# Making the keys of a graph attention's second layer inside the first layer's collecting stage

## The edit

`next_keys` is gone. In layer 0, `soften_collect` takes the steps in reversed order (the lists of sources, local destinations, blocks and scores are turned round first; layer 1 does this too), and from its fourth half on it makes one node block of layer 1's K per half, three halves behind that block's place in the order. The last blocks follow the loop. Wk and Wq of layer 1 are split at the start of the collecting loop, Wv and Ws at the start of layer 1's scoring. In `first_keys` the low parts of Wv and Ws move from GpSimd to VectorE, K has four output buffers instead of two, and the list work sits between other blocks.

```diff
@@ soften_collect
-                gather_rows(nc, k, pool, k.v_d, rows, index, TURNS - 1, first_index,
+                nc.gpsimd.tensor_copy(src_up[:], flip(k.src_t[:, 0:STEPS].rearrange("p s t -> p (s t)"))).then_inc(sources_turned, 1)
+                pool.wait_ge(sources_turned, 1)
+                gather_rows(nc, k, pool, k.v_d, rows, src_up[:], index, TURNS - 1, first_index,
...
+                def blocks_in(half, turn):
+                    if not isinstance(half, int) or half < HALVES - READY:
+                        load_when_free(half + READY, (turn + READY) % TURNS)
+                    store_xt(half - 4, turn % 2)
+                    if not isinstance(half, int) or half > 4:
+                        store_k(half - 5, (turn + 1) % 2)
+                    load_skip(half - 2)
...
+                def turn(j):
+                    pe.wait_ge(x_ready, j + 1)
+                    pe.wait_ge(lo_ready, j + 1)
+                    for c in range(KC):
+                        last = nc.tensor.transpose(xt_ps[:, c * P:(c + 1) * P], x[:, c * P:(c + 1) * P], k.ident[:])
+                    last.then_inc(x_turned, 1)
+                def key_product(j, u, items):
+                    for i in items:
+                        if i == 0:
+                            pe.wait_ge(lo_ready, j + 2)
+                            wait_from(pe, k_taken, j - 1)
+                        c, m = (KC, 0) if i == SIDE - 1 else (i // 3, i % 3)
+                        last = side_product(nc, out_ps[u], xt[:, u], w_k, k.bias[KEY_BIAS, :], k.ones[KEY_BIAS, :].bitcast(F32R), c, m)
+                        if i == SIDE - 1:
+                            last.then_inc(product, 1)
...
                         last.then_inc(summed, 1)
+                        if products[h]:
+                            key_product(2 * it + h - 4, h, range(2 * (s % HALF), min(2 * (s % HALF) + 2, SIDE)))
+                        if turns[h] and s % HALF == 5:
+                            turn(2 * it + h - READY)
+                if not more:
+                    with pe.Fori(0, LOOPS) as it:
+                        body(it, (False, False), (False, False))
+                else:
+                    body(0, (False, False), (False, False))
+                    body(1, (False, True), (False, False))
+                    body(2, (True, True), (True, True))
+                    with pe.Fori(3, LOOPS) as it:
+                        body(it, (True, True), (True, True))
+                    key_product(BLOCKS - 2, 0, range(SIDE))
+                    turn(BLOCKS - 1)
+                    key_product(BLOCKS - 1, 1, range(SIDE))
...
+                def assemble(j, own, part):
+                    sums_at, total = (block_sums(own)[:, at] for at in (slice(0, C), slice(C, AGG)))
+                    if part == 0:
+                        v.tensor_scalar(inv[:], total, 1e-16, None, ALU.add).then_inc(x_steps, 1)
...
+                        if at == 4 and not (last and h == 1):
+                            place_e(2 * it + h + 1, 1 - h)
...
+                        if blocks[h]:
+                            j = 2 * it + h - READY
+                            if at == 1:
+                                dve.wait_ge(added, HALF * (2 * it + h) + SUMS)
+                                own = node_block(dve, j)
+                                assemble(j, own, 0)
+                            if at in (2, 3):
+                                assemble(j, own, at - 1)
+                            if at == 7:
+                                low_part(j, 1 - h)
...
+                        if highs[h] and at == 0:
+                            high_part(half - 4, h, 16 * (it - 2))
+                        if takes[h] and at == 2:
+                            take_k(half - 5, 1 - h, 16 * (it - 3 + h))
@@ score
+                        if later and which > 0:
+                            pe.wait_ge(w_lo, which)
@@ graph_attention
-                    else:
-                        next_keys(nc, k, layer)
```

More of the change, by code:

```diff
@@ L206, in first_keys @@
         xt_stored = [ph.sem(f"xt_stored{u}") for u in range(XS)]
-        k_stored = [ph.sem("k_stored0"), ph.sem("k_stored1")]
+        k_stored = [ph.sem(f"k_stored{u}") for u in range(KS)]
         dst_in, steps, counted, summed = (ph.sem(n) for n in ("dst_in", "steps", "counted", "summed"))
@@ L572, in link_chunks, with weight_low, between @@
                         v.tensor_scalar(t[:], t[:], -1.0, BIG, ALU.add, ALU.mult)
-                between = {1: low_rows, 2: sizes, 3: ranks, 4: blocks_of_steps, 5: rows_of_steps, 6: order_of_blocks, 8: own_edges,
-                           9: local_numbers, 10: edge_keys, 12: take_tables, 13: spread_keys, 17: mark_starts, 18: scale_starts,
-                           19: link_chunks}
+                def weight_low(i):
+                    dve.wait_ge(w_hi, i)
+                    v.tensor_tensor(split_at[i][1][:], raw[:, i % 2], split_at[i][0][:].bitcast(F32), ALU.subtract)
+                def between(b):
+                    if b == 2:
+                        sizes()
+                        ranks()
+                    elif b == 3:
+                        blocks_of_steps()
+                        rows_of_steps()
+                    elif b == 4:
+                        order_of_blocks()
+                    elif b == 5:
+                        low_rows()
+                    elif b in (7, 8):
+                        weight_low(b - 5)
+                    elif b == 9:
+                        own_edges()
+                    elif b == 10:
+                        local_numbers()
+                        edge_keys()
+                    elif b == 12:
+                        take_tables()
+                        spread_keys()
+                    elif b == 16:
+                        mark_starts()
+                    elif b == 17:
+                        scale_starts()
+                    elif b == 18:
+                        link_chunks()
                 dve.wait_ge(dst_in, 16)
@@ L782, in next_keys @@
+                    between(b)
         ph.give_back()
@@ L837, in score @@
         tally = in_work(2 * HALF * TPS * (HEADS - DVE_HEADS1)).rearrange("p (u t h) -> p u t h", u=2, h=HEADS - DVE_HEADS1)
+        later = layer > 0
+        if later:
+            with ExitStack() as early:
+                early.enter_context(nc.sbuf_tensor("score_pad", [P, BLOCKS * 2 * C - 2 * KC * C], F32))
+                w_raw = early.enter_context(nc.sbuf_tensor("score_w_raw", [P, 2, KC, C], F32))
         q = ph.sb("q", [P, BLOCKS * 2 * C], F32R)
@@ L920, in _ @@
                     load_local(pair, pair)
+                if later:
+                    for i in range(2):
+                        sp.dma_start(w_raw[:, i], matrices[i][layer].rearrange("(c p) n -> p c n", p=P)).then_inc(w_raw_in[i], 16)
                 load_xt(first_node(1), 1)
@@ L1051, in _, with weight_low, body @@
                 q_low(0)
-                def body(it, sides, heads, last):
+                def weight_low(i):
+                    dve.wait_ge(w_hi, i + 1)
+                    nc.vector.tensor_tensor(split_at[i][1][:], w_raw[:, i], split_at[i][0][:].bitcast(F32), ALU.subtract
+                                            ).then_inc(w_lo, 1)
+                def body(it, sides, heads, last, weights=False):
                     for h in range(2):
@@ L1069, in body @@
                                 add_up(n + s - 1, s - 1, heads)
+                            if weights and h == 0 and s in (1, 3):
+                                weight_low(s // 2)
                             if s == 1 and sides[h][0]:
@@ L1101, in _ @@
                 q_hi(0)
+                if later:
+                    for i in range(2):
+                        act.wait_ge(w_raw_in[i], 16)
+                        nc.scalar.activation(split_at[i][0][:], w_raw[:, i], ACT.Copy).then_inc(w_hi, 1)
                 def body(it, sides, heads):
@@ L1131, in soften_collect @@
 def soften_collect(nc, k, layer):
+    more = layer + 1 < LAYERS
     with ExitStack() as stack:
         ph = Phase(nc, stack, f"coll{layer}")
-        fresh = ph.sb("fresh", [P, SLOTS + 1])
-        fwd = ph.sb("fwd", [P, SLOTS])
-        bwd = ph.sb("bwd", [P, SLOTS])
         seeds = [ph.sb(f"seeds{i}", [1, HEADS, CHUNKS]) for i in range(2)]
@@ L1153, in soften_collect @@
         e_now = ph.sb("e_now", [P, 2, HALF * TPS, HEADS])
+        src_up = ph.sb("src_up", [P, TILES], I32)
+        local_up = ph.sb("local_up", [P, LISTED * TPS])
+        block_up, order_up = ph.sb("block_up", [1, STEPS], I32), ph.sb("order_up", [1, BLOCKS], I32)
+        inv = ph.sb("inv", [P, HEADS])
+        with ExitStack() as early:
+            fresh, fwd, bwd = (early.enter_context(nc.sbuf_tensor(f"coll{layer}_{n}", [P, w], F32))
+                               for n, w in (("fresh", SLOTS + 1), ("fwd", SLOTS), ("bwd", SLOTS)))
+        if more:
```

(167 more changed lines are left out.)

335 lines of the change are left out of this document (114 added, 221 removed).

## The computation

```python
for l in range(2):
    q = (x @ Wq[l] + bq[l]).reshape(N, H, D)
    k = (x @ Wk[l] + bk[l]).reshape(N, H, D)
    v = (x @ Wv[l] + bv[l]).reshape(N, H, D)
    a = (q[dst] * k[src]).sum(-1) * scale
    amax = segment_max(a, dst)
    e = exp(a - amax[dst])
    denom = segment_sum(e, dst)
    alpha = e / (denom[dst] + 1e-16)
    agg = segment_sum(alpha[:, :, None] * v[src], dst).reshape(N, C)
    x = agg + (x @ Ws[l] + bs[l]) + enc
x = layer_norm(x, ln_g, ln_b)
x = relu(x @ W1 + b1) @ W2 + b2 + x
x = layer_norm(x, ln_g, ln_b)
return layer_norm(x_in + x + enc)
```

## Where the time went without the edit

| what | value |
|---|---|
| median of 3 runs | 2927.46 us (2919.41 to 2937.24) |
| profiled execution, its own time | 2902.57 us |
| its span in the profile | 2900.8 us |
| busy: PE, DVE, ACT, POOL | 72%, 62%, 52%, 52% |

### Profiler output for the unedited kernel

How to read it: one execution, slowest core, us unless ns; L and a number is a source line. 1 busy time by engine, 2 the same in 40 slices (tenths; PEclk the granted TensorE clock), 3 DMA queues, 4 the chain that set the end, 5 groups by cost and what they waited for, 6 DMA issues and landing times. The chain is left out here.

```text
span 2900.8 us, 41448 instructions
## 1 busy us (share of the span) xinstructions
PE 2088.2 (72%) x7640; PEld 1569.3 (54%) x7641; DVE 1799.3 (62%) x2558; ACT 1520.8 (52%) x8358; POOL 1516.2 (52%) x1521
## 2 busy tenths in 40 slices
PE   6677777775377676686677777776376676677998
PEld 5555555553255555565455555553255555565776
DVE  6466666667755455576466666657755555567895
ACT  2266666666355455462266666666354555563221
POOL 2355555554666565531355555554665565544563
PEclk9888988886688888898888888886698888898999
DMA  7666767775666565547667767675665555543111
GB/s 264 230 208 205 215 206 218 208 220 155 172 172 173 153 171 160 157 114 249 218 202 213 221 202 216 202 218 157 172 174 159 164 164 162 155 123 127 59 58 42
DMA packets 199802, 511.87 MB, mean 176 GB/s; under 512 B 37738, under 2 KB 60394, under 8 KB 199348
## 3 DMA queue, kind: packets, MB, share of 16 engines
q0 software_dynamic: 114976, 377.05, 45.4%
q1 hardware_dynamic: 81876, 128.80, 13.1%
q10 hardware_dynamic: 2880, 5.24, 0.6%
HBM read 451.59 MB, written 59.06 MB: 176 GB/s over the span
## 5 line engine op out<-in xcount | busy, mean ns | idle before, releaser
L1253 PE MATMUL coll_banks<-coll_ev,coll_hot 128*128 128x260 f32 x2816 | 768.5, 436 | 316.7 <-DVE all_work L1326 241.5
L815 POOL DMA_INDIRECT all_work<-k_rows,all_work x704 | 669.0, 950 | 512.7 <-DVE all_work L1023 278.9
L815 POOL DMA_INDIRECT coll_rows<-v_rows,coll_index x704 | 666.4, 947 | 459.3 <-issue 231.6
L1253 PEld LDWEIGHTS coll_banks<-coll_ev,coll_hot 128*128 128x128 f32 x2816 | 600.6, 218 | 484.5 <-DVE all_work L1326 289.4
L1112 ACT ACTIVATE all_work<-all_work 128x64 f32<-128x64 f32 x2752 | 666.0, 243 | 236.0 <-issue 201.2
L988 PE MATMUL score_q_ps<-score_q,score_hot 128*128 x1408 | 477.0, 469 | 286.8 <-DVE score_hot L1014 82.8
L1023 DVE TENSOR_TENSOR all_work<-score_q_ps,all_work 128x1024 f32<-128x1024 f32 x352 | 430.2, 1222 | 359.5 <-remote 159.8
L1112 ACT ACTIVATION_READ_ACCUMULATOR all_work<-all_work 128x1 f32 x2752 | 519.5, 189 | 154.1 <-issue 152.7
L1326 DVE TENSOR_TENSOR all_work<-all_work,coll_banks 128x520 f32 x352 | 244.2, 694 | 484.8 <-DMA x_turned<-keys_xt 265.9
L1396 ACT ACTIVATE coll_ev<-coll_rows,coll_e_now 128x64 f32<-128x64 f32 x2112 | 537.0, 332 | 0.0
L988 PEld LDWEIGHTS score_q_ps<-score_q,score_hot 128*128 128x128 f32 x1408 | 305.7, 226 | 414.5 <-issue 354.6
(11 more groups left out here) (243 smaller groups left out, 2269.6 us busy)
## 6 DMA issues: line engine op xcount, KB each, us to landing
score_xt<-x_turned SPq DMA_DIRECT2D x42, 512.0 KB
x_turned<-keys_xt SPq DMA_DIRECT2D x40, 512.0 KB, 4.6
all_work<-k_rows,all_work POOLq DMA_INDIRECT x704
score_local<-local_dst SPq DMA_DIRECT2D x176, 64.0 KB
coll_rows<-v_rows,coll_index POOLq DMA_INDIRECT x704
k_rows<-keys_k_out SPq DMA_DIRECT2D x40, 256.0 KB, 3.8
score_skip<-in_x SPq DMA_DIRECT2D x40, 256.0 KB
v_rows<-score_v_out SPq DMA_DIRECT2D x40, 256.0 KB
```

The costliest lines, as they stand in the source:

```text
L815: nc.gpsimd.indirect_dma_start(rows[:, slot, t, :], None, table, at).then_inc(arrived[slot], 16)
L1253: last = nc.tensor.matmul(sums[s % SUMS][:, part, :], m, ev[:, s % EVS, t, part * AGG // 2:(part + 1) * AGG // 2], start=t == 0, stop=t == ...
```

## Expected

The prediction took K's separate stage to lie wholly on the path and the collecting steps to wait for gathered rows. 106.7 - 35 - 18 - 4 = 50 us less gave 2877 us, range 2840 to 2920 us.

## Timing with the edit

The edit saved 2.3% of the run time.

The changed kernel takes 2861.96 us (median of 10 runs, 2837.79 to 2870.31) beside 2926.47 us for the kernel before (median of 10, 2918.92 to 2937.24). The ratio is 0.9768 with a 95% interval of 0.974 to 0.9796: faster by 64.5 us, or 2.3%. The profiled execution took 2864.77 us, its span 2863.0 us.

A forecast was written before the change was run, and what follows sets the result against it.

The forecast's parts named there:

- 18 of tail: Behind the collecting loop's last step: assembling, transposing, splitting and multiplying the last block, stores, change of stage; about 18 us.
- 4 of ends: Splitting Wv and Ws at the start of the scoring stage and turning the tables round add about 4 us.
- The stage removed, less the tail: Between collecting and layer 1's scoring: K's own stage, 106.7 us wholly on the path, goes; about 18 us stay.
- The work hides in the loop: First collecting stage: TensorE's load rises from some 18 to 23.6 us per 25.8 us half, fitting on average; loss 35 us.
- Where the loop loses: First collecting stage: gathers arrive in bursts, and TensorE catches up more slowly after each wait; 35 us over the stage.
- The steps wait for gathered rows: First collecting stage: steps of about 3.23 us wait for gathered rows; GpSimd spends 0.95 us on each of two gathers.
- The price of one product: K's block in the collecting loop: 13 products at 0.386 us each; with four transposes about 5.7 us a block.
- The way to a slower kernel: Collecting loop: K's product, little hidden between sums, returns 114 to 140 us; 2957 to 2983 us; slower by over 0.5%: 0.08.
- The rearranged first stage, counted as zero: First stage, before layer 0's scoring: its rearrangement was counted as zero gain or loss.
- Turning the tables round and splitting Wv and Ws, 4 us: Turning the tables round, and splitting Wv and Ws at the scoring stage's start, were to add about 4 us together.

## Looking back

### Why the prediction was right, and which of its terms were off

The change moves the second layer's K from a stage of its own into the first layer's collecting loop, and the kernel went from 2926.47 to 2861.96 us, 64.5 us less (ratio 0.974 to 0.9796). The main cause: between the last addition of the collecting stage and layer 1's scoring 103.7 to 104.9 us lay wholly on the path, and 15.8 us are left, while the loop that took in the work grew only from 544.5 to 570.5 us. With the separate stage put back, and only the reversed order of the steps and the rearranged first stage kept, the kernel took 2927.08 us, ratio 0.9993 to the kernel before: the gain is the merged stage's.

Forecast were 2877 us in a range of 2840 to 2920, as 106.7 us of stage gone, 35 back in the loop, 18 of tail and 4 of ends. By terms:

- **The stage removed, less the tail: right.** 106.7 less 18 is 88.7 us; the traces show 87.9. (The stage was read 1.8 us too long, because the addition taken as the last was the last but one.)
- **The work hides in the loop: right, but the 35 us were too much.** The loop grew by 26.0 us against the second trace of before, by 37.7 against the first, and by 18.6 against the kernel with the reversed order and no K in the loop, so traces of stages leave the size open. The medians narrow it: that kernel and the changed one differ by 65.1 us, and their stretches between the last addition and layer 1's scoring by 88.7 us (104.5 and 15.8), so that some 24 us came back, against 35 and 4 forecast (an estimate from two medians of ten runs and two traces).
- **Where the loop loses: wrong.** The argument was that TensorE, idle 30% of the loop, would have room on average, and would lose time all along by catching up more slowly after each wait for gathered rows. With 11 of a block's 13 products left out, the stretch from the first gather to the last went from 583.6 to 581.4 us, so that nearly all of the products' time is hidden there, to within the 10.9 us by which two traces of the kernel before differ. Behind the last gather, where TensorE is 94% busy, the stretch took 29.9 to 31.3 us in the three traces without K in the loop, 40.6 us after the change, where K adds 11.8 us of busy time to TensorE, 37.0 us with the products one step later, and 35.6 us with most of them left out. The step that failed is the even spread of the loss: the products cost where the gathers have ended, and hardly at all while gathers are being issued.
- **The steps wait for gathered rows: not so.** In all eight traces the last record of a step's arrival, and the last bytes of its gathers by the packets of their queue, stand at least 21 us before VectorE weighs its rows (44 to 47 us by the median), and some 3.3 us behind the issue of the step's second gather. The ring, the buffers for sixteen steps' gathered rows, is full of rows that have arrived, and GpSimd waits for a place in it. The idle time of VectorE that the profile puts down to a transfer of an earlier stage (`x_turned<-keys_xt`, 107.2 us of 400 before) stands before its addition, and by the kernel's text the addition waits for no rows, but for TensorE's sums. So the pause that lets the products hide is one in which VectorE waits for a sum and TensorE for the addition of an earlier one. It comes only while gathers are issued: in the second trace of before 74 of 158 additions began over 2.5 us after the end that the profile gives the step's sums, and none of the 18 behind the last gather. What holds these sums up is not shown.
- **The price of one product: too low.** It was taken as 0.386 us from the stage of its own; in the loop 168 products took 82.7 us, 0.49 each. Both add two rows whose spans overlap; counted together, the products were busy 0.27 us each in the old stage (65.2 us for 240) and 0.44 in the loop (73.3 us for 168). The granted clock, a mean of the levels 1.2 and 2.4 GHz, differs: it was 0.94 to 1.00 (1.00 is 2.4 GHz) from 1340 to 1400 us of the old stage, where TensorE was 77 to 92% busy, and 0.85 in the loop from 850 to 1250 us, where it pauses between sums; that alone does not make up the difference.
- **The way to a slower kernel: did not come.** It had K's products stand in TensorE's order with little of them hidden, and lengthened by contention with the gathers, so that 114 to 140 us would come back; some 24 did. With the blocks' transfers cut to 8 of 128 partitions, traffic fell from 191 to 161 GB/s, and the stage stayed at 571.8 us (570.5): contention under some 10 us, by which single traces differ, stays possible, more does not.
- **The rearranged first stage, counted as zero: mis-sized.** It ends 8 to 9 us earlier; with the old one put back the kernel took 2872.11 us, 10.1 more by medians whose intervals overlap. About half of it seems to be handed back at once: VectorE's last product of layer 0's scores was done at 704.4 to 711.5 us in the five traces with the rearranged stage, and at 711.1 to 716.2 in the three with the old one.
- **Turning the tables round and splitting Wv and Ws, 4 us: too high.** Both softmax stretches grew by 0.8 us, and layer 1's scoring did not grow, so some 2 us. The reversed order itself, with the scores copied per half, was not priced in the loops; the kernel that has it without the merged K gained nothing from the earlier first stage, so it may cost a few us, but two traces of the kernel before differ by 10 us in a collecting stage, and this isn't resolved. That the order and the first stage came to nothing together (2927.08 beside 2926.47 us), as both were counted, is luck.

The loop grew by 10.0 us behind the last gather and by 14.7 between the first gather and the last (568.9 to 583.6). For the 14.7 us no cause is shown. The reversed order (574.4 us there without K) and TensorE's waits for VectorE's low part (580.7 us with the products one step later) would be parts of it, each within what single traces differ by. VectorE's own work there, which rose from 310.8 to 347.7 us, was left out in no run.

The Trainium skill, Perfetto Trace Analysis, section Identifying the Most-Contended Engine, says that matmul busy share is a poor measure of how near TensorE is to its limit. The trace agrees in that busy time does not add up: the products, biases and transposes of K are busy for 114.8 us in the collecting stage by their own rows, and TensorE's busy time rose by 67 us (380.9 to 448.1), and the stage by 26. The Trainium skill, Perfetto Trace Analysis, section Optimization Strategy, says that stretches with different limits may gain from being interleaved. The trace agrees too: a stretch in which TensorE stood idle 122.3 us of 400 took in one paced by TensorE, VectorE and their hand-overs.

### What to carry to other kernels

A stage that stands between two barriers is worth its whole length, and a neighbouring loop whose engines all pause can take its work in for a part of its price: here 88 us of stage went and some 24 came back. Price the merged work nearly in full for what is left in the ring behind the last gather (10.0 us longer for 11.8 us of work) and for the blocks behind the last step, and at little where the loop pauses anyway. Before a loop is called paced by gathers, see when the rows arrived: the name that a profile gives to a wait can be that of an older transfer. Put the product that needs another engine's result where that engine has already passed it: one step later the wait of 19.2 us fell to 1.7, though the gain in time was not separated from zero. And take a second trace of the kernel before, before stages are compared: here one stage differed by 11.6 us between two traces of the same kernel, nearly half of the cost that was to be found.

### What was not expected of the hardware

The loop is not held by any one engine's or queue's load: in the second trace of before GpSimd was busy 55% (299.8 of 545 us) and the DMA engines 54% at 154 GB/s, and taking transfers out of the changed kernel, from 191 to 161 GB/s, did not shorten it. Nor do the rows come late. The first row below is of the first trace of before from 850 to 1250 us (busy time, mean, then idle time and what the profile says ended it), the others are of the second: two gathers of GpSimd with 3.5 us between them, in which it waits for the ring, one of VectorE's additions whose wait is put down to a transfer of an earlier stage, and two windows (start:end, length, then busy time and count of TensorE, its weight loads, VectorE, ScalarE and GpSimd, granted clock, DMA share and GB/s): one 2.7 us behind the end of the first of these gathers, the other behind the stage's last gather.

```profile
L1326 DVE TENSOR_TENSOR all_work<-all_work,coll_banks 128x520 f32 x125 | 86.8, 694 | 188.0 <-DMA x_turned<-keys_xt 107.2 <-PE coll_banks L1253 69.5 <-issue 10.3
```

```profile
980.37 0.95 POOL L815 DMA_INDIRECT coll_rows<-v_rows,coll_index  x1 [0.30 <-issue]
984.81 0.95 POOL L815 DMA_INDIRECT coll_rows<-v_rows,coll_index  x1 [3.49 <-ACT coll_ev L1396]
```

```profile
982.55 0.70 DVE L1326 TENSOR_TENSOR all_work<-all_work,coll_banks 128x520 f32 x1 [6.33 <-DMA x_turned<-keys_xt]
```

```profile
984.00:986.00 2.00, 2.00 (x6) 1.58 (x5) 1.92 (x3) 1.62 (x8) 0.95 (x1) 0.50 0.00 0
1285.00:1315.00 30.00, 28.32 (x128) 24.24 (x128) 27.64 (x42) 22.57 (x98) 0.00 (x0) 1.00 0.03 9
```

In both the traffic is down to nothing or nearly so: all rows asked for have arrived, while some sixteen steps are still to be weighed. Yet a step takes 3.25 us while gathers are issued and 1.70 us behind the last one, in the same trace. So the slow steps go with gathers being issued, without their rows being waited for; by what the two are tied, no run tried.

A difference of two weight matrices' parts (128x2048 in f32) took 4.5 us on GpSimd and 2.3 us on VectorE: the rows of the kernel with the old first stage, and of the changed one.

```profile
L277 POOL TENSOR_TENSOR layer_w_skip_lo<-keys_raw,layer_w_skip_hi 128x2048 fp32r<-128x2048 f32 x1 | 4.6, 4561 | 10.7 <-ACT layer_w_skip_hi L383 10.7
L277 POOL TENSOR_TENSOR layer_w_v_lo<-keys_raw,layer_w_v_hi 128x2048 fp32r<-128x2048 f32 x1 | 4.5, 4526 | 0.0
```

```profile
L574 DVE TENSOR_TENSOR layer_w_v_lo<-keys_raw,layer_w_v_hi 128x2048 fp32r<-128x2048 f32 x1 | 2.3, 2279 | 0.0
L574 DVE TENSOR_TENSOR layer_w_skip_lo<-keys_raw,layer_w_skip_hi 128x2048 fp32r<-128x2048 f32 x1 | 2.3, 2278 | 0.0
```
